# The value product of windowed attention on TensorE: heads inside halves instead of halves inside heads

## The chip, the cores and the metric

The kernel runs on one core of one Trainium2 chip. The metric is the time of one execution in microseconds (us), the median of three runs. A profile was taken of one execution; it lists every instruction of the engines: PE (TensorE, matmuls), PEld (its weight loads), ACT (ScalarE), DVE (VectorE), POOL (GpSimd), and SP (SyncE, which issues the DMAs).

## The reference

Two transformer stacks (each of two layers) lie around one global attention. Layers of the stacks, cut to what matters here:

```python
# x: (4 sequences, 1024 tokens, 128); 8 heads of 64; windows of 64 tokens
q, k, v = split(shift_token(x) @ wqkv, 3)
q, k = rotary_xpos(l2norm(q) * qs, l2norm(k) * ksc)
bk, bv = look_around(bk), look_around(bv)          # window before + own window
sim  = einsum('bhwid,bhwjd->bhwij', bq, bk)        # 64 queries x 128 keys
attn = softmax(where(mask, -max, sim))
out  = einsum('bhwij,bhwjd->bhwid', attn, bv)      # the change is in this product
x = x + out @ wo
x = x + gated_gelu(layernorm(shift_token(x)) @ w1 + b1) @ w2 + b2
# around them:
x = x + 0.5 * stack(layernorm(x))
x = x + attention(layernorm(x))                    # global, one head
x = x + 0.5 * stack(layernorm(x))
```

Every query looks at its own window of 64 tokens and at the one before, so each query has 128 keys.

## The kernel before

The 1024 tokens of a sequence are 8 tiles of 128 tokens; a tile holds two windows. A stack runs 2 layers x 4 sequences x 8 tiles = 64 tiles, and there are two stacks, so 128 tiles pass through the windowed attention. The tiles go through a software pipeline that is written out by hand: `pipeline(engine, step, stack)` calls `step` once for each place, and in one step an engine works on several tiles at different stages. The stages, by how many steps a tile is behind its load: TH (1, transpose of the input h), QKV (2), TQK (4, transposes of k and q, then the scores), ATT (5, transposes of the probabilities and the value product), WO (6, output projection), FFN_IN (7). After each 8 tiles a burst of the FFN runs (L345 on TT and QK, gelu on ACT, L746). The first 8 steps and the last are written out; the others are a loop of 8 steps each (`Fori`), at whose end each engine jumps back.

Within a step the order on each engine is the order of the program text. On PE it is: k_r and q_r transposes (L578 into QK), first half of the probabilities' transposes (TT), output projection of the tile before (L644), QKV product (L345), second half of the probabilities' transposes, mask (L601) and scores of heads 0 to 3 (L611, L615, L618), **the value product (L689)**, scores of heads 4 to 7, transposes of h and h2n (L578 into VB), transposes of o_n (L578 into OB).

The scores: for two pairs of heads each, L611 takes all 128 queries; L615 takes queries 0 to 63 against the tile before (it is left out in the first tile of a sequence, `if i:`), and L618 takes queries 64 to 127. L615 writes output partitions 0 to 63, L618 partitions 64 to 127.

The value product has 16 matmuls a tile. For each head, one matmul gives the 64 queries of the first window (`w` = 0, output partitions 0 to 63, values from `v_prev`) and one the 64 queries of the second (`w` = 1, partitions 64 to 127, values from `v_own`). Each has the 64 columns of the transposed probabilities `pT` as its weights and 64 columns of values as its moving operand. All are float32 and independent; only the last one signals (`s_o`).

`s_o` releases DVE's normalisation o_n (L979), which PE transposes into OB (L578) and ACT copies to oT (L1149 through the helper at L1093) for L644 in the next step. DVE takes the row maximum of the scores (L890, `top`) and makes `shift` (L898) of it, which releases ACT's exponentials (L1099). ACT's order within a step: copies kT and qT, exponentials of heads 4 to 7, copies v_own and pT, squares (L1132), exponentials of heads 0 to 3, copies hT, h2T and oT. GpSimd makes norms (L1238, L1247), k_r (L1242), and the sums q_r (L1252) and k_a (L1254).

Of the kernel before, what the change touches and what calls it, by code (L numbers as in the profile page):

```python
# [25 lines left out]
HEADS = 8  # L26
# [48 lines left out]
def need(eng, sem, count):  # L75

    if not isinstance(count, int) or count > 0:
        eng.wait_ge(sem, count)
# [29 lines left out]
def build(nc, x_in, w_attn, b_attn, kq_gain, v_gain, wqkv, qk_gain, wo_in, ln_gb, w1_in, b1_in, w2_in,  # L108
# [8 lines left out]
    with ExitStack() as ctx:  # L117
        def sb(name, shape, dt=F32):
            return ctx.enter_context(nc.sbuf_tensor(name, shape, dt))
# [54 lines left out]
        v_own = sb("v_own", [P, TILES, INNER])  # L174
        v_prev = sb("v_prev", [P, TILES, INNER])
# [398 lines left out]
        def _(pe):  # L574
# [47 lines left out]
            def step(stack):  # L622
                def f(tile, burst, before):
# [58 lines left out]
                    if t := tile(ATT):  # L682
                        b = t.i % 2
                        pe.wait_ge(s_pTv, t.count())
                        pe.wait_ge(s_pTa, t.count())
                        need(pe, s_xm, t.count(back=1))
                        for hd in range(HEADS):
                            for w, v in ((0, v_prev), (1, v_own)):
                                last = mm(OB[64 * w:64 * w + 64, hd * DH:hd * DH + DH],  # L689
                                          pT[:, hd, 64 * w:64 * w + 64], v[:, t.i, hd * DH:hd * DH + DH],  # L690
                                          start=True, stop=True)
                        last.then_inc(s_o, 1)
# [650 lines left out]
```

## Time and profile before

| | us |
|---|---|
| Median of three runs | 2054.11 |
| Lowest and highest | 2050.95 and 2057.27 |
| The profiled execution's own time | 2050.95 |
| Its span, first to last instruction | 2049.1 |

| engine | busy us | share of the span |
|---|---|---|
| PE | 1697.7 | 83% |
| PEld | 1414.3 | 69% |
| DVE | 1462.1 | 71% |
| ACT | 1236.4 | 60% |
| POOL | 1091.7 | 53% |

Matmuls are pipelined, so a recorded matmul of 0.22 us may be followed by the next one 0.06 us later; what a run of them takes is read from their starts, not from their lengths. A float32 matmul is recorded as two passes with a weight load each. The granted clock of PE was 0.938 of 2.4 GHz over the whole span.

### The profile page before, as it was taken

The numbers are of one execution on the slowest core, as the hardware profiler recorded it, in microseconds if no ns is written. First come the engines' busy times: TensorE is split into PE (matmuls) and PEld (weight loads), VectorE is DVE, ScalarE is ACT, GpSimd is POOL, SyncE is SP. The second block draws the span as 40 slices with busy tenths as digits, with TensorE's granted clock in tenths as the row PEclk, the third lists the DMA queues.
The fourth block names the chain that finished last, engine by engine and source line by source line (L and its number), as shares of the span: only waits on it lengthen the run. The fifth ranks groups of instructions, "written<-read, shape, count | busy, mean of one in ns | idle before, by whom it ended". The sixth has DMA issues, their size and how long they took to land.

```text
span 2049.1 us, 46234 instructions
## 1 busy us (share of the span) xinstructions
PE 1697.7 (83%) x14712; PEld 1414.3 (69%) x14712; DVE 1462.1 (71%) x3770; ACT 1236.4 (60%) x3443; POOL 1091.7 (53%) x1090
## 2 busy tenths in 40 slices
PE   1898989888989899747757749999897899998984
PEld 1687878777878787625535538777786777787873
DVE  6786868676868687455665648878776768787773
ACT  1686868666868686412212328767766767677671
POOL 3774748464848475221131147656666657566650
PEclk9999999999999999968978979999998999999997
DMA  7231212122112121031010032121213121112113
GB/s 251 73 88 39 47 43 55 48 74 62 46 42 49 39 48 34 13 126 42 0 41 20 0 85 49 38 49 36 54 47 84 43 61 43 48 37 51 39 32 105
DMA packets 183658, 111.91 MB, mean 55 GB/s; under 512 B 86720, under 2 KB 164128, under 8 KB 182944
## 3 DMA queue, kind: packets, MB, share of 16 engines
q1 hardware_dynamic: 183456, 109.12, 20.2%
q8 instruction: 138, 2.26, 0.5%
q14 instruction: 64, 0.52, 0.1%
HBM read 43.41 MB, written 23.42 MB: 33 GB/s over the span
## 4 chain that ended last, share of the span: by engine, by line
PE 59%; ACT 16%; DVE 9%; issue 7%; SPq 4%; DMA 3%; POOL 2%; DVEq 0%; ACTq 0%; POOLq 0%
PE QK L345 12%; ACT probs L1099 6%; PE SC L611 6%; PE TT L578 6%; PE OB L689 4%; PE SC L615 4%; PE VB L345 4%; ACT kT L1093 3%; PE TT L345 3%; PE QK L578 3%; PE OB L644 3%; PE SC L601 2%; PE OB L746 2%; PE VB L746 2%; ACT qT L1093 2%
## 5 line engine op out<-in xcount | busy, mean ns | idle before, releaser
L1099 ACT ACTIVATE probs<-SC,shift,qgain 128x128 f32<-128x128 f32 x1024 | 454.5, 457 | 99.6 <-DVE shift L898 99.4
L1225 POOL TENSOR_TENSOR ve<-mv,epsilon 128x1 f32<-128x1 f32 x128 | 24.3, 190 | 554.0 <-DVE mv L942 554.0
L345 PE MATMUL QK<-w_qkv,hT 128*128 128x512 f32 x768 | 224.8, 431 | 65.3 <-ACT qT L1093 27.0
L890 DVE TENSOR_REDUCE top<-SC 128x4 f32<-128x512 f32 x256 | 175.5, 686 | 97.8 <-PE SC L618 96.7
L951 DVE TENSOR_TENSOR rope_c<-QK,rope 128x512 f32<-128x512 f32 x256 | 175.0, 684 | 80.5 <-PE QK L345 78.0
L1093 ACT ACTIVATE kT<-QK 64x512 f32<-64x512 f32 x256 | 152.0, 594 | 120.6 <-PE QK L578 119.1
L345 PEld LDWEIGHTS QK<-w_qkv,hT 128*128 128x128 f32 x768 | 144.9, 203 | 109.9 <-issue 52.9
L578 PE MATMUL TT<-ident,probs 128*128 128x128 f32 x1280 | 194.7, 280 | 30.4 <-ACT probs L1099 23.7
L1238 POOL TENSOR_TENSOR rnorm<-clip,mhalf 128x8 f32<-128x8 f32 x128 | 211.5, 1652 | 10.4 <-DVE clip L907 10.3
L1247 POOL TENSOR_TENSOR qgain<-clip,mhalf 128x8 f32<-128x8 f32 x128 | 209.4, 1636 | 0.6 <-ACT probs L1099 0.4
L1099 ACT ACTIVATION_READ_ACCUMULATOR probs<-SC,shift,qgain 128x1 f32 x1024 | 208.4, 204 | 0.0
L578 PEld LDWEIGHTS TT<-ident,probs 128*128 128x128 f32 x1280 | 155.8, 144 | 70.6 <-issue 23.8
L956 DVE TENSOR_TENSOR rope_s<-QK,rope 128x256 f32<-128x256 f32 x512 | 190.9, 414 | 0.0
L1252 POOL TENSOR_TENSOR q_r<-rope_c,rope_s 128x512 f32<-128x512 f32 x128 | 163.1, 1274 | 50.8 <-DVE rope_s L956 50.8
L611 PE MATMUL SC<-kT,qT 128*128 128x128 f32 x1024 | 169.9, 289 | 0.0
L618 PE MATMUL SC<-kT,qT 128*64 128x128 f32 x1024 | 167.4, 286 | 0.0
L1093 ACT ACTIVATE v_own<-VB 128x512 f32<-128x512 f32 x128 | 76.6, 598 | 149.8 <-PE VB L345 149.8
L611 PEld LDWEIGHTS SC<-kT,qT 128*128 128x128 f32 x1024 | 145.3, 192 | 27.9 <-issue 1.2
L1254 POOL TENSOR_TENSOR k_a<-rope_c,rope_s 128x512 f32<-128x512 f32 x128 | 163.5, 1277 | 0.0
L989 DVE TENSOR_REDUCE norm<-sq 128x16 f32<-128x1024 f32 x128 | 154.6, 1208 | 4.6 <-ACT sq L1132 4.6
L644 PE MATMUL OB<-w_o,oT 128*128 128x128 f32 x1024 | 146.7, 289 | 8.4 <-DMA w_o<-wo_in 6.0
L1132 ACT ACTIVATE sq<-QK 128x1024 f32<-128x1024 f32 x128 | 131.1, 1025 | 29.0 <-DVE rope_s L956 28.8
(141 smaller groups left out, 4371.6 us busy)
## 6 DMA issues: line engine op xcount, KB each, us to landing
v_prev<-v_own SPq DMA_DIRECT2D x256, 128.0 KB, 2.3
x_att<-stream SPq DMA_DIRECT2D x128, 64.0 KB, 2.1
h<-stream SPq DMA_DIRECT2D x256, 32.0 KB, 1.8
stream<-x_new SPq DMA_DIRECT2D x32, 256.0 KB
w_qkv<-qkv_d SPq DMA_DIRECT2D x3, 1536.0 KB, 7.5
h<-x_mid SPq DMA_DIRECT2D x128, 32.0 KB
h<-x_mid SPq DMA_DIRECT2D x128, 31.8 KB
rope<-rope_d SPq DMA_DIRECT2D x24, 128.0 KB, 3.3
```

The lines of the kernel that those rows point to most:

```text
L345: last = mm(dst, fr(left(a)), fr(right(b)), start=(k == 0), stop=(k == 2))
L578: return nc.tensor.transpose(dst, src, ident[:])
L611: last = mm(sc[:, c, :, 0, :], qT[:, b, c, :], kT[:, b, c, :, 0:64], start=False, stop=True, skip_group_check=True)
L618: last = mm(sc[64:128, c, :, 1, :], qT[:, b, c, 64:128], kT[:, b, c, :, 64:128], start=False, stop=True, skip_group_check=True)
L644: last = mm(OB[:, 0:DIM], oT[:, c, :], w_o[:, c, :], start=(c == 0), stop=(c == PAIRS - 1))
L890: v.tensor_reduce(top[:, t.i % 2, 4 * half:4 * half + 4], SC[:, half * 512:half * 512 + 512].rearrange("q (h k) -> q h k", h=4), AX, ALU.m ...
L951: v.tensor_tensor(qk(rope_c[:])[:, m], src, rope[:, i, m, 0:1, :].to_broadcast([P, HEADS, DH]), ALU.mult)
L956: last = v.tensor_tensor(qk(rope_s[:])[:, m, :, a:a + 32], src[:, :, o:o + 32], sin[:, :, a:a + 32].to_broadcast([P, HEADS, 32]), ALU.mult)
L1093: return nc.scalar.activation(dst, src, ACT.Copy)
L1099: last = nc.scalar.activation(probs[:, b, hd, :], SC[:, hd * P:hd * P + P], ACT.Exp, bias=shift[:, b, hd:hd + 1], scale=qgain[:, b, hd:hd ...
L1238: g.tensor_tensor(rnorm[:, b, :], clip2[:, b, 8:16], mhalf[:, 0:8], ALU.pow).then_inc(s_rn, 1)
L1247: g.tensor_tensor(qgain[:, b, :], clip2[:, b, 0:8], mhalf[:, 0:8], ALU.pow).then_inc(s_qg, 1)
```

## The change

The two loops around the matmul of L689 change places. The 16 matmuls of a tile, their operands and their results are the same; the order is now all 8 heads of the first window, then all 8 heads of the second. The waits ahead and the signal behind stay where they are.

```diff
                         need(pe, s_xm, t.count(back=1))
-                        for hd in range(HEADS):
-                            for w, v in ((0, v_prev), (1, v_own)):
+                        for w, v in ((0, v_prev), (1, v_own)):
+                            for hd in range(HEADS):
                                 last = mm(OB[64 * w:64 * w + 64, hd * DH:hd * DH + DH],
                                           pT[:, hd, 64 * w:64 * w + 64], v[:, t.i, hd * DH:hd * DH + DH],
                                           start=True, stop=True)
                         last.then_inc(s_o, 1)
```

PE's order before, from the scores of heads 0 to 3 to the scores of heads 4 to 7 in an ordinary step (the pair of rows of L689 stands there 8 times; OB is the output, pT the weights):

```order
L611 MATMUL SC<-kT,qT 128x2x64 x2
L615 MATMUL SC<-kT,qT 64x2x64 x2
L618 MATMUL SC<-kT,qT 64x2x64 x2
L689 MATMUL OB<-v_prev,pT 64x64
L689 MATMUL OB<-v_own,pT 64x64
...
L611 MATMUL SC<-kT,qT 128x2x64 x2
L615 MATMUL SC<-kT,qT 64x2x64 x2
L618 MATMUL SC<-kT,qT 64x2x64 x2
```

And the same place now:

```order
L611 MATMUL SC<-kT,qT 128x2x64 x2
L615 MATMUL SC<-kT,qT 64x2x64 x2
L618 MATMUL SC<-kT,qT 64x2x64 x2
L689 MATMUL OB<-v_prev,pT 64x64 x8
L689 MATMUL OB<-v_own,pT 64x64 x8
L611 MATMUL SC<-kT,qT 128x2x64 x2
L615 MATMUL SC<-kT,qT 64x2x64 x2
L618 MATMUL SC<-kT,qT 64x2x64 x2
```

The eight matmuls into partitions 64 to 127 moved behind the eight into partitions 0 to 63; nothing else on PE moved, and no other engine's order changed.

## Rows read from the trace of the kernel before

**Rows 1.** The page's chain that ended last, by engine, share of the span.
```profile
PE 59%; ACT 16%; DVE 9%; issue 7%; SPq 4%; DMA 3%; POOL 2%; DVEq 0%; ACTq 0%; POOLq 0%
```

**Rows 2.** Lines of PE by shape: form, count | busy us, mean ns | idle.
```profile
L689 PE MATMUL OB<-v_prev,pT 128*64 128x64 f32 x2048 | 143.0, 223 | 1.5 <-issue 1.5
L689 PE MATMUL OB<-v_own,pT 128*64 128x64 f32 x2048 | 140.3, 222 | 0.0
```

**Rows 3.** Timeline of PE, ordinary tile: start us, us, engine, line, what.
```profile
613.07 0.32 PE L615 MATMUL SC<-kT,qT 128*64 128x128 f32 x1
613.09 0.32 PE L618 MATMUL SC<-kT,qT 128*64 128x128 f32 x1
613.23 0.27 PE L615 MATMUL SC<-kT,qT 128*64 128x128 f32 x1
...
613.56 0.22 PE L689 MATMUL OB<-v_prev,pT 128*64 128x64 f32 x1
613.57 0.22 PE L689 MATMUL OB<-v_own,pT 128*64 128x64 f32 x1
...
614.45 0.22 PE L689 MATMUL OB<-v_own,pT 128*64 128x64 f32 x1
614.60 0.49 PE L611 MATMUL SC<-kT,qT 128*128 128x128 f32 x2
```

**Rows 4.** Timeline of PE, first tile of a sequence.
```profile
146.00 0.24 PE L689 MATMUL OB<-v_prev,pT 128*64 128x64 f32 x1
...
146.16 0.27 PE L618 MATMUL SC<-kT,qT 128*64 128x128 f32 x1
146.16 0.27 PE L689 MATMUL OB<-v_prev,pT 128*64 128x64 f32 x1
...
146.37 0.22 PE L689 MATMUL OB<-v_own,pT 128*64 128x64 f32 x1
146.38 0.27 PE L689 MATMUL OB<-v_prev,pT 128*64 128x64 f32 x1
...
147.07 0.40 PE L689 MATMUL OB<-v_own,pT 128*64 128x64 f32 x4
```

**Rows 5.** Chain of waits in time, one step: start us, us, what.
```profile
658.95 1.63 PE QK L345 x6
...
663.18 0.93 PE OB L689 x32
```

**Rows 6.** Timeline of PE and ACT at the end of that step.
```profile
665.55 0.60 PE L578 MATMUL OB<-ident,o_n 128*128 128x128 f32 x4
...
666.31 0.62 ACT L1093 ACTIVATE oT<-OB 128x512 f32<-128x512 f32 x1
...
668.01 0.60 ACT L1093 ACTIVATE qT<-QK 128x512 f32<-128x512 f32 x1
...
668.71 0.71 PE L345 MATMUL QK<-w_qkv,hT 128*128 128x512 f32 x2 [0.35 <-issue]
```

**Rows 7.** Timeline of PE and ACT, the last tile of a stack.
```profile
2003.80 0.66 PE L578 MATMUL OB<-ident,o_n 128*128 128x128 f32 x4 [0.58 <-DVE o_n L979]
...
2004.49 0.60 ACT L1093 ACTIVATE oT<-OB 128x512 f32<-128x512 f32 x1 [0.96 <-PE OB L578]
```

**Rows 8.** Timeline of PE and ACT, a step with ACT late.
```profile
635.65 0.60 PE L578 MATMUL OB<-ident,o_n 128*128 128x128 f32 x4
...
636.91 0.62 ACT L1093 ACTIVATE oT<-OB 128x512 f32<-128x512 f32 x1
```

**Rows 9.** Timeline of ACT, a step with an FFN burst.
```profile
676.72 1.28 ACT L1158 ACT_TABLE_LOAD   x1
```

**Rows 10.** Timeline of PE, a step that ends in the loop's jump.
```profile
1350.27 1.09 PE L578 MATMUL QK<-ident,k_r 128*128 128x128 f32 x4 [3.08 <-issue]
```

**Rows 11.** Timeline of DVE and POOL at the end of the step.
```profile
666.13 0.77 DVE L898 SCALAR_TENSOR_TENSOR shift<-top,qgain 128x4 f32<-128x4 f32 x1
...
666.84 1.28 POOL L1254 TENSOR_TENSOR k_a<-rope_c,rope_s 128x512 f32<-128x512 f32 x1
```

## The prediction, made before the changed kernel ran

> **What bounds the kernel now.** I read the page first, then the chain of waits, then the grouped lines of TensorE, then the timeline of single steps. The chain runs through PE for 59% of the span and ACT is next with 16% [rows 1], so the kernel is mostly a queue of matmuls, one pass of the pipeline per tile ("a step"), with 128 attention tiles in all. The value product of line 689 appears on that chain: in the step from 658.95 to 668.71 it is a single piece of 0.93 us of PE time [rows 5].
>
> The grouped lines show how that piece is made. A float32 matmul of this line is recorded as two passes; 8 heads give 16 passes a tile for v_prev and 16 for v_own, x2048 of each over 128 tiles [rows 2]. The busy time of each half is 140 to 143 us, that is 1.1 us a tile each, and if they ran one after the other they would need 2.2 us a tile, while the chain has 0.93. They run beside each other: in the ordinary tile v_prev starts at 613.56 and v_own at 613.57, on the two halves of the array's columns (output partitions 0 to 63 and 64 to 127), and the 16th v_own pass starts at 614.45, so a pass of one half takes (614.45 - 613.57) / 15 = 0.0587 us [rows 3]. 32 passes pass in the time of 16.
>
> **What decides whether they still overlap.** The change issues all 16 v_prev passes, then all 16 v_own passes. Everything hangs on how far ahead of a busy half the other half may start. Two places of the trace tell it.
> - L615 (left half, two matmuls, 4 passes) stands wholly in front of L618 (right half, 4 passes), yet L618 starts at 613.09, 0.02 behind L615's first pass, with L615's second at 613.23 [rows 3]. So a start may go past 3 waiting passes.
> - In the 14 pipelined first tiles of a sequence L615 is left out, and the left half is free for v_prev while L618 holds the right half. v_prev does not run away. Its third pass (head 1) starts at 146.16, together with the third of L618's four: in front of it in the program then wait one L618 pass and both passes of v_own's head 0, which is 3. Its fifth (head 2) starts at 146.38, just behind v_own's first pass at 146.37: 3 wait again [rows 4]. Both times it had to wait until exactly 3 earlier passes were left.
>
> So my model: the order of issue is kept, and each half holds one running pass and 3 waiting ones. Under it v_own's first pass can be taken when the last v_prev pass enters the queue of its half, at the start of v_prev's 13th pass, 12 x 0.0587 = 0.70 us after the first. Before, it started with it. Its weights are then not loaded ahead: L615's second pass, after such a start, came 0.16 behind the first [rows 3], where a pass of that width has 0.11 (two of v_own's 0.0587), so 0.05 more. The last pass of line 689 starts 0.70 + 0.05 = **0.75 us later per tile**. The next matmul, L611, starts 0.15 behind it as now (614.60 against 614.45) [rows 3], because it takes the whole width.
>
> Bounds of that step: nothing, if the queue takes 16 passes and both halves start together; 16 x 0.0587 + 0.05 = 0.98 if v_own waits for all of v_prev. I take 0.75, which is what both places agree on. In the 14 first tiles v_prev may start under L618 unhindered: 13 passes from 146.00 put v_own's first effective start at about 146.77 and its last at 147.65, where now the last of the four in the merged row from 147.07 starts at 147.25 [rows 4]; 0.40 more.
>
> The Trainium skill (TensorE: Matmul & The Clock Gate, Part 3, on packing small matmuls) says that TensorE pulls weight loads ahead within a 64-deep window, and that matmuls themselves are strictly in program order in start and end. By the window alone 32 passes with their weight loads would just fit and the change would cost nothing; by strict order the two halves would barely touch and 0.98 would hold. The trace agrees with neither in full: L618 started before L615's second pass.
>
> **What of the 0.75 us reaches the end.** The change adds and removes no instruction: 16 matmuls a tile before and after, no DMA, no wait. Behind line 689 on PE stand the scores of the next tile's second half (L611 to L618), two transposes, the four of o_n, then k_r, q_r, the probabilities and the output projection; all come 0.75 later. Ahead of the next QKV product stands ACT: copies oT, kT and qT, back to back, qT ending at 668.61 and QKV starting at 668.71 [rows 6]. PE waits 0.35 there, but for that copy, so this wait is no slack. The slack is where ACT takes over: the o_n transposes end at 665.55 + 0.60 = 666.15 and oT starts at 666.31 [rows 6]. Where ACT stood idle (the last tile of each stack) oT starts at 2004.49, 0.03 behind the transposes' end at 2003.80 + 0.66 [rows 7]; with 0.04 for it, ACT itself was 0.12 late in this step, with the exponentials that start from the scores ahead of line 689. An ordinary step then grows by 0.75 - 0.12 = 0.63.
>
> I took that gap (end of the o_n transposes to start of oT) for all 128 tiles:
> - 59 steps, gap up to 0.17: 59 x 0.63 = 37.2 us.
> - 19 steps, gap 0.21 to 0.29, so some 0.55 each: 10.5.
> - 11 steps, gap 0.31 to 0.49, some 0.42 each: 4.6.
> - 13 steps with ACT really late, as at 636.91 against 635.65 + 0.60 = 636.25, gap 0.66 [rows 8]: 1.6 together.
> - 14 first tiles of a sequence, 0.40 less their gap: 1.8.
> - 12 steps that end in the loop's jump, where PE stands still for 3.08 us between the o_n transposes and k_r [rows 10]. The other engines are done by then, so the jump only comes later: 7 x 0.75, and some 0.53 in the 5 where DVE is late with o_n: 7.9.
>
> The sum is 63.6 us. The 15 steps with an FFN burst are among the first four lines: there oT is followed by the table load of 1.28 us at 676.72 [rows 9] and the gelu, so the same gap counts. The middle stage (global attention) doesn't run line 689.
>
> The profiled execution took 2050.95 us (its span 2049.1), so it becomes some 2115; the median of the three runs, 2054.11, is 3.2 higher. **Forecast: 2118 us, +64, or 3.1%.** A measurement of this kernel tells about 0.3% (6 us) from no change.
>
> **The rivals.**
> - *No slower (the other side).* If one half's queue, or a window in front of both, takes 16 passes or more, v_own starts 0.01 behind v_prev as now and every term is nothing: 2054. For it: L618 past L615. Against it: v_prev in the first tile waited with its half of the array free, which a deep queue would not have made it do [rows 4]. It decides from 16 passes of lookahead on. 8%.
> - *A deeper queue than counted, or more cover.* With 7 waiting passes instead of 3 the cost per tile is 0.52, and the same list gives 37 us: 2091. For it: the first tile shows the rule where waits of v_own lie between; a run of 16 for one half has no row. 12%.
> - *No overlap at all.* v_own starts behind v_prev's last pass, 0.98 a tile; the list gives 92 us: 2146. Against it: L615 and L618. 13%.
> - *A collision of DVE with GpSimd.* DVE's shift, four numbers a row, starts at 666.13, takes 0.77 us and ends just when GpSimd goes from q_r to k_a, at 666.84 [rows 11]: it seems to be held while GpSimd adds. 0.75 later it arrives at 666.88, with k_a, 1.28 long, just begun. Held to k_a's end at 668.12 instead of 666.90, it would bring norm, hT and so the QKV product up to 1.22 later instead of 0.63; I take the middle, 0.9. In the 89 steps of the first three lines that makes 80, with the last three lines 91 us: 2145; but a step that is longer lets GpSimd fall ahead again, so I expect it in a third of the steps, most of it under ACT's 0.63. 11% for it ruling.
>
> My forecast has 54%; 2% is left for faster, should DVE be held by GpSimd less often than now. Without the slower half of the unlikely cases the range is **2087 to 2148**: it takes in the bounds 0.52 and 0.98 per tile and leaves out no change and the mixture of the last two rivals. Slower by over 0.3%: 54 + 12 + 13 + 11 = 90%; within 0.3%: 8%; faster: 2%.
>
> **What the profile of the changed kernel would show.** In an ordinary tile: v_prev passes alone, 0.0587 apart, then v_own's first 0.70 us behind v_prev's first, beside the last 3 or 4 of them; its last start 1.63 behind v_prev's first instead of 0.89; L611 0.15 later. The chain's piece of line 689 grows from 0.93 to about 1.7. PE's wait before the QKV product stays near 0.35, ordinary steps last 10.4 us instead of 668.71 - 658.95 = 9.76 [rows 5, 6]. The steps where ACT was late hardly move. The forecast is wrong if v_own starts with v_prev (then nothing changes), or if steps grow by clearly more than line 689 does; then the third or the fourth rival holds, and the length of shift tells which.

## The result

| | before | after |
|---|---|---|
| Median, us | 2053.27 (4 runs) | 2111.43 (4 runs) |
| Lowest and highest, us | 2050.95 and 2057.27 | 2105.78 and 2113.18 |
| Span of the profiled execution, us | 2049.1 | 2108.0 |
| PE busy, us | 1697.7 | 1782.1 |
| Granted clock of PE over the span | 0.938 | 0.939 |

The changed kernel is slower: ratio 1.0277, 95% interval 1.0257 to 1.0298; between the medians of the table lie 58.2 us. The forecast was 2118, 64 us slower, with a range of 2087 to 2148.

The page's chain that ended last, by engine, of the kernel after [rows 1 before]:

```profile
PE 69%; DVE 9%; issue 8%; ACT 7%; DMA 3%; SPq 3%; POOL 2%; DVEq 0%; POOLq 0%; ACTq 0%
```

PE went from 59% to 69% and ACT from 16% to 7%: of the two engines that shared the chain, PE has pushed ACT off much of it.

The lines of PE by shape, after (form, count | busy us, mean ns | idle) [rows 2 before]:

```profile
L689 PE MATMUL OB<-v_own,pT 128*64 128x64 f32 x2048 | 146.6, 225 | 0.0
L689 PE MATMUL OB<-v_prev,pT 128*64 128x64 f32 x2048 | 140.4, 222 | 1.5 <-issue 1.5
```

The counts are what they were, and the busy time is within 6.3 us of it for either half. Nothing in this view says that 58 us are gone; what changed is *when* the passes start. The table above has a sign of it: PE's busy time as a whole rose by 84.4 us, since time in which both halves work counts once there. Where it comes from, the timeline shows. The value product of an ordinary tile after, timeline of PE (start us, us, engine, line, what) [rows 3 before]:

```profile
663.88 0.92 PE L689 MATMUL OB<-v_prev,pT 128*64 128x64 f32 x13
664.58 0.27 PE L689 MATMUL OB<-v_own,pT 128*64 128x64 f32 x1
664.63 0.22 PE L689 MATMUL OB<-v_prev,pT 128*64 128x64 f32 x1
...
664.81 0.92 PE L689 MATMUL OB<-v_own,pT 128*64 128x64 f32 x13
...
665.66 0.71 PE L611 MATMUL SC<-kT,qT 128*128 128x128 f32 x4
```

12 passes of v_prev go alone; v_own's first starts at 664.58, 0.70 us after v_prev's first and with v_prev's 13th (the last of the row of x13 from 663.88). The last three of v_prev run beside the first passes of v_own, and then 13 of v_own go alone (the row of x13 from 664.81). Of 32 passes only the middle overlaps.

The same value product in the chain of waits (start us, us, what), with the end of its step [rows 5 before]:

```profile
659.81 1.64 PE QK L345 x6
...
664.06 1.67 PE OB L689 x32
...
670.21 1.64 PE QK L345 x6
```

1.67 us against 0.93 before, +0.74. From QKV product to QKV product it is 670.21 - 659.81 = 10.40 us, against 9.76. Timeline of PE, ACT, DVE and POOL at the end of that step [rows 6 and 11 before]:

```profile
667.17 0.60 PE L578 MATMUL OB<-ident,o_n 128*128 128x128 f32 x4
667.22 1.28 POOL L1254 TENSOR_TENSOR k_a<-rope_c,rope_s 128x512 f32<-128x512 f32 x1
...
667.75 0.77 DVE L898 SCALAR_TENSOR_TENSOR shift<-top,qgain 128x4 f32<-128x4 f32 x1
667.80 0.60 ACT L1093 ACTIVATE oT<-OB 128x512 f32<-128x512 f32 x1
...
670.21 0.47 PE L345 MATMUL QK<-w_qkv,hT 128*128 128x512 f32 x1 [0.24 <-issue]
```

The transposes of o_n end at 667.17 + 0.60 = 667.77 and oT starts at 667.80, 0.03 behind, where before it was 0.16. ACT now waits for PE in each ordinary step.

Where the difference between the two traces lies, step by step, in the same classes as in the prediction. The bursts of the FFN have a line of their own here; in the prediction they stood among the other lines, all but one within the first three.

| steps | forecast | measured |
|---|---|---|
| gap up to 0.17 | } | 50 steps, +30.5 |
| gap 0.21 to 0.29 | } 52.3 | 14 steps, +6.3 |
| gap 0.31 to 0.49 | } | 10 steps, +3.2 |
| FFN bursts | } | 14 steps, +7.5 |
| ACT really late | 1.6 | 12 steps, +0.9 |
| first tiles of a sequence | 1.8 | 14 steps, +1.0 |
| steps with the loop's jump | 7.9 | 12 steps, +6.6 |
| from the first stack's last tile to the second stack's first | 0 | +2.1 |
| sum | 63.6 | 57.9 |

The sum of the right column is taken before rounding; with 1.0 us at both ends of the program it makes the spans' 58.9. The split is rougher than the sum, as it depends on where one step is said to end. Cut at the start of the o_n transposes, the bursts have 6.1 us and the steps with the jump 7.7; cut at the start of the QKV product, 9.7 and 5.9.

### The profile page after: what moved, and what is told of

The parts are those of the page before. It is cut to its first block, busy times and chain, and to the rows that moved or that the text cites. A ratio compares the mean times of both kernels' runs of the same rounds, so it can differ in the third digit from the quotient of the medians.

```text
span 2108.0 us, 46234 instructions
## 1 busy us (share of the span) xinstructions
PE 1782.1 (85%) x14712; PEld 1504.1 (71%) x14712; DVE 1462.3 (69%) x3770; ACT 1256.6 (60%) x3443; POOL 1091.2 (52%) x1090
## 3 DMA queue, kind: packets, MB, share of 16 engines
q8 instruction: 138, 2.26, 0.5%
## 4 chain that ended last, share of the span: by engine, by line
PE 69%; DVE 9%; issue 8%; ACT 7%; DMA 3%; SPq 3%; POOL 2%; DVEq 0%; POOLq 0%; ACTq 0%
PE QK L345 12%; PE OB L689 9%; PE SC L611 6%; PE TT L578 6%; PE SC L615 5%; PE VB L345 4%; PE QK L578 4%; PE OB L644 4%; PE TT L345 3%; PE SC L601 3%; ACT probs L1099 2%; PE OB L746 2%; PE VB L746 2%; PE OB L578 2%; PE VB L578 2%
## 5 line engine op out<-in xcount | busy, mean ns | idle before, releaser
L1238 POOL TENSOR_TENSOR rnorm<-clip,mhalf 128x8 f32<-128x8 f32 x128 | 211.5, 1653 | 12.7 <-DVE clip L907 12.4
L611 PE MATMUL SC<-kT,qT 128*128 128x128 f32 x1024 | 169.0, 288 | 0.0
L618 PE MATMUL SC<-kT,qT 128*64 128x128 f32 x1024 | 166.6, 285 | 0.0
L611 PEld LDWEIGHTS SC<-kT,qT 128*128 128x128 f32 x1024 | 144.3, 191 | 27.5 <-issue 0.6
```

The source lines that it names most:

```text
L611: last = mm(sc[:, c, :, 0, :], qT[:, b, c, :], kT[:, b, c, :, 0:64], start=False, stop=True, skip_group_check=True)
L1238: g.tensor_tensor(rnorm[:, b, :], clip2[:, b, 8:16], mhalf[:, 0:8], ALU.pow).then_inc(s_rn, 1)
```

## The experiments

In the first four the theory is that of the prediction: the order of issue is kept, and passes of one half may start past at most three waiting passes of the other. Each is made from the kernel before, unless its text says otherwise.

**1. Blocks of two heads per half.**

```diff
-                        for hd in range(HEADS):
-                            for w, v in ((0, v_prev), (1, v_own)):
+                        for hd, w, v in [(hd, w, v) for at in range(0, HEADS, 2)
+                                         for w, v in ((0, v_prev), (1, v_own)) for hd in range(at, at + 2)]:
```

> The value product of line 689 in blocks of two heads: 4 passes for v_prev, 4 for v_own, and so on. Theory (three waiting passes of one half may be passed over by the other half, a fourth may not): v_own's first pass starts beside v_prev's first, as with alternating heads; first to last start of line 689 stays 0.89 us, the time stays within 0.3% of the kernel before. Rival A (a half can only start once the other half's run is done or nearly done, whatever its length): about 3 passes more per tile, 0.2 us, some 6 us in all or more. Rival B (the queue is much deeper, and v_own was late in the changed kernel for another reason, such as its own operands): no change here either, and none in blocks of four.

Measured: 2053.94 us, ratio 1.0004 (0.9984 to 1.0025). Timeline of PE in an ordinary tile, the start of the value product and the matmul behind it:

```profile
648.87 0.22 PE L689 MATMUL OB<-v_prev,pT 128*64 128x64 f32 x1
648.88 0.26 PE L689 MATMUL OB<-v_own,pT 128*64 128x64 f32 x1
...
649.95 0.71 PE L611 MATMUL SC<-kT,qT 128*128 128x128 f32 x4
```

Two heads are four passes: one runs, three wait, and v_own's first pass starts 0.01 behind v_prev's. The order within the blocks is the change's order. It costs 0.04 us a tile (649.95 - 648.87 = 1.08 up to L611, against 1.04 before [rows 3]), which my expectation had at nothing, and none of it reaches the end: an ordinary step lasts 9.78 us, and the time is unchanged. So it isn't the alternation of single heads that the kernel before needs.

**2. Blocks of four heads.** The same edit with 4 in place of 2.

> The same in blocks of four heads, 8 passes each. Theory: v_own's first pass starts when v_prev's fifth does, 4 x 0.0587 = 0.235 us late; with the weights not loaded ahead each time a half has run dry (0.05, up to three times) the last start of line 689 comes 0.24 to 0.38 later than with alternating heads. Of this 0.12 is hidden behind ACT in an ordinary step, so steps of 9.77 become 9.9 to 10.03 and the whole kernel is 12 to 25 us (0.6 to 1.2%) slower than before. Rival A (no overlap of runs): 0.98 per tile as for blocks of eight, 58 us or more. Rival B (deeper queue): nothing.

Measured: 2077.50 us, ratio 1.0105 (1.0070 to 1.0139). Timeline of PE, ordinary tile:

```profile
657.29 0.45 PE L689 MATMUL OB<-v_prev,pT 128*64 128x64 f32 x5
657.53 0.27 PE L689 MATMUL OB<-v_own,pT 128*64 128x64 f32 x1
...
657.75 0.28 PE L689 MATMUL OB<-v_own,pT 128*64 128x64 f32 x2
657.82 0.27 PE L689 MATMUL OB<-v_prev,pT 128*64 128x64 f32 x1
...
658.11 0.27 PE L689 MATMUL OB<-v_own,pT 128*64 128x64 f32 x1
...
658.72 0.71 PE L611 MATMUL SC<-kT,qT 128*128 128x128 f32 x4
```

The rule can be read three times in one tile. v_own's first starts at 657.53, with v_prev's 5th of 8: three wait. v_prev's 9th starts at 657.82, beside v_own's 5th (the two of the row from 657.75 are its 4th and 5th), and not at 657.76, when its half came free: three wait. v_own's 9th starts at 658.11, with v_prev's 13th: three wait. The whole takes 657.29 to 658.72, or 1.43 us, against 613.56 to 614.60, or 1.04, before [rows 3]: +0.39, and ordinary steps last 10.03 us, +0.26. Had seven passes been able to wait, v_own's first would have started with v_prev's first, and nothing would have shown here; the second rival of the prediction falls.

**3. The other half first.**

```diff
-                        for hd in range(HEADS):
-                            for w, v in ((0, v_prev), (1, v_own)):
+                        for w, v in ((1, v_own), (0, v_prev)):
+                            for hd in range(HEADS):
```

> All eight heads of v_own first, then all eight of v_prev. Theory: the mirror image: v_prev's first pass starts 0.70 us behind v_own's first, the piece grows by 0.74 per tile as in the changed kernel, and in the first tile of a sequence, where v_prev could start early under L618, it now can't: there the growth is 0.74 instead of 0.40. Whole kernel 55 to 65 us slower than before. Rival B (v_own itself is late for its operands, not for the order): v_own starts when it does now in the changed kernel and both halves end later, or v_prev overlaps in full and the growth is less.

Measured: 2114.97 us, ratio 1.0299 (1.0255 to 1.0343). Timeline of PE, ordinary tile:

```profile
663.63 0.92 PE L689 MATMUL OB<-v_own,pT 128*64 128x64 f32 x13
664.33 0.27 PE L689 MATMUL OB<-v_prev,pT 128*64 128x64 f32 x1
...
665.41 0.71 PE L611 MATMUL SC<-kT,qT 128*128 128x128 f32 x4
```

A mirror image, to 0.01 us. The first tile of a sequence came out as expected too: v_prev can no longer start early under L618, and the step of that tile, from QKV product to QKV product, lasts 680.54 - 670.12 = 10.42 us where the changed kernel has 680.24 - 670.21 = 10.03. It isn't v_own, its buffer or the side of the array that is slow, but the length of the run.

**4. Half of the heads left out.** How much would PE gain if this product cost half?

```diff
-                        for hd in range(HEADS):
+                        for hd in range(HEADS if t.it is None and t.c == 0 else HEADS // 2):
```

> Order as in the kernel before, but heads 4 to 7 of the value product are left out in all tiles except the first of each stack, so those heads' output is stale. PE has 0.47 us less to do per tile. Theory (ACT stands 0.12 us behind PE in an ordinary step, through the exponentials, hT, h2T and oT): an ordinary step goes from 9.77 to 9.65 and no lower, the gap from the end of the o_n transposes to oT grows from 0.16 to about 0.5, the whole kernel gains 10 to 18 us (0.5 to 0.9%). Rival (PE alone sets the steps): 0.47 in nearly each of 128 tiles, 45 to 55 us faster.

Measured: 2013.84 us, ratio 0.9833 (0.9773 to 0.9894). The four runs lie far apart, from 2002.36 to 2030.27, and the profiled one is the fastest; why the others took longer isn't shown. The gain is about 38 us where 10 to 18 were expected, and it isn't where it was expected. Timeline of PE and ACT at the end of an ordinary step:

```profile
623.84 0.46 ACT L1099 ACTIVATE probs<-SC,shift,qgain 128x128 f32<-128x128 f32 x1 [0.51 <-DVE shift L898]
...
624.68 0.60 PE L578 MATMUL OB<-ident,o_n 128*128 128x128 f32 x4
...
625.90 0.62 ACT L1093 ACTIVATE oT<-OB 128x512 f32<-128x512 f32 x1
```

The gap is 0.62 instead of 0.16, and ordinary steps still last 9.77 us: the 0.47 us that PE saved is spent in waiting for ACT. What bounds the kernel before in an ordinary step is the round that ends with ACT's copies, 9.77 us, with PE's own order 0.12 behind it. ACT isn't busy through all of that round: before its exponentials it waits 0.51 us for DVE's shift, which waits for the scores of heads 0 to 3. These stand ahead of line 689, so line 689 isn't part of this round. That is why work added to line 689 costs nearly in full and work taken away from it brings nothing in an ordinary step; my expectation had put the floor 0.12 lower, on the wrong engine. The gain came in the 12 steps that hold the loop's jump, 14.5 us on average before and 10.5 here, from the start of the o_n transposes to the next. The waits of PE, kernel before and then this one (engine, line, waited for: us in total, times, longest us):

```profile
PE QK L578 <- issue: 38.6, 12, 3.8
PE QK L345 <- ACT qT L1093: 27.0, 45, 1.5
```

```profile
PE QK L345 <- ACT qT L1093: 60.6, 103, 1.5
...
PE QK L578 <- issue: 0.4, 2, 0.2
```

The standstill of 3.1 us at the jump [rows 10] is gone, 38.6 us in 12 places. And so are packets of the queue that fetches instructions (queue, kind: packets, MB, share); the page of before, then of this kernel:

```profile
q8 instruction: 138, 2.26, 0.5%
```

```profile
q8 instruction: 26, 0.43, 0.1%
```

112 packets fewer over 12 jumps, about nine a jump, of 16.4 KB each (2.26 MB / 138). In the trace of the kernel before nine packets start between the jump at 1346.1 and the one at 1446.6: two around the standstill, at 1347.1 and 1350.6, and the others spread over the round. With half of the heads left out none starts between 181 and 776 us. PE's body of one loop round has 1,816 instructions in the kernel before (852 matmuls and as many weight loads) and in the changed one, 1,560 here. So a new theory, J: from each jump on PE fetches its body again, and stands still until the start of it is there, unless the body is short enough. The Trainium skill (Runtime: NRT & Kernel Launch, Instruction fetch mechanics) says that instructions come in blocks of 16 KiB, 256 of them, and that a taken branch whose target isn't in the current window of two pages waits until it has been fetched. The packets' size agrees with the first, and the standstill with the second where the body has 1,816 instructions. The body of 1,560 is far longer than two such blocks as well, and its jump takes 0.21 us and fetches nothing; there the measurement decides.

**5. and 6. No jump on PE.** The two pipeline loops of PE are written out, those of the other engines stay; once from the kernel before and once from the changed kernel.

```diff
-def pipeline(eng, step, stack):
+def pipeline(eng, step, stack, unrolled=False):
...
-    with eng.Fori(1, ITERS) as it:
-        for j in range(TILES):
-            step(tile_of(it, j), burst_of(it, j), burst_of(it, j - 1))
+    if unrolled:
+        for it in range(1, ITERS):
+            for j in range(TILES):
+                step(tile_of(it, j), burst_of(it, j), burst_of(it, j - 1))
+    else:
+        with eng.Fori(1, ITERS) as it:
...
-            pipeline(pe, step(0), 0)
+            pipeline(pe, step(0), 0, unrolled=True)
```

> The kernel before, with the two pipeline loops written out on PE alone (7 x 8 steps each instead of a loop of 8), all other engines looping. Half of the value product's heads left out had taken 3.4 us off each of the 12 loop jumps of PE and nothing off ordinary steps. Theory J (that was the jump itself: PE's code of 1,819 instructions a round has to be fetched again at each jump, and a shorter body is not): without jumps the 12 steps that stood still for 3.1 to 3.8 us shrink by that, ordinary steps stay at 9.77, the kernel gains 35 to 45 us (1.7 to 2.2%). Rival K (the missing matmuls freed those steps for another reason, such as the queue behind the burst): nothing changes without jumps, or the stall moves to another place.

> The changed kernel (all v_prev, then all v_own), with PE's two loops written out. Theory: the jumps and the order are independent costs: against the written-out kernel with alternating heads it is slower by 50 to 62 us, as with loops, about 12 of the 0.75 us per jump step now counted as ordinary ones; against the kernel before 10 to 22 us slower. Rival: the jumps hid part of the order's cost (or the order part of the jumps'), then the difference between the two written-out kernels is 70 us or more, or 40 or less.

Measured, in the same comparison: 2015.16 us from the kernel before, ratio 0.9816 (0.9794 to 0.9838), and 2058.64 from the changed one, 1.0035 (1.0021 to 1.0050), both against the kernel before. The first is 36 us faster than the kernel before with the same work on every engine, and **the fastest full version of this study**. Timeline of PE and ACT at a place where the loop jumped (the line numbers are 5 higher):

```profile
684.08 0.66 PE L583 MATMUL OB<-ident,o_n 128*128 128x128 f32 x4
...
684.57 0.60 PE L583 MATMUL QK<-ident,k_r 128*128 128x128 f32 x4
...
685.61 0.62 ACT L1098 ACTIVATE oT<-OB 128x512 f32<-128x512 f32 x1
```

k_r's transpose follows 0.49 behind, without a wait, where it stood at 1350.27 with 3.08 of idle time ahead [rows 10]. The 12 steps shrink from 14.5 us on average to 10.7. The written-out body is fetched as well, as the page's queue shows:

```profile
q8 instruction: 113, 1.85, 0.4%
```

These packets come one after the other all through the two stacks, and PE doesn't stand still for them. So it isn't the fetching that costs 3 us, but that at the jump PE waits for it.

The standstill had a second price, in PE's clock. Stretches of the kernel before, ahead of the jump at 1346.1 and from the end of its standstill on (us, length, busy us and instructions of PE, PEld, DVE, ACT and POOL, granted clock of PE, DMA share, GB/s):

```profile
1340.00:1346.00 6.00, 5.20 (x65) 4.17 (x65) 5.20 (x11) 4.75 (x15) 5.92 (x6) 1.00 0.27 61
1350.20:1356.20 6.00, 5.93 (x24) 5.66 (x25) 1.70 (x7) 3.54 (x11) 0.60 (x2) 0.50 0.03 6
```

Behind the standstill the granted clock was 0.50, that is 1.2 GHz instead of 2.4, and k_r's four transposes took 1.09 us [rows 10] where they take 0.60 in the rows above. In the kernel before this happened behind all 12 standstills, each time for 3.4 or 6.8 us. Unrolled, the clock stayed at 1.00 behind k_r's transposes at 684.57.

The second gave a miss: I expected 50 to 62 us between the two unrolled kernels, and there are 43.5. The rival on record had named 40 or less, or 70 or more, and wasn't met either; the lower side was nearer. The difference lies in the second stack. From its first to its last o_n transposes the changed order costs 31.1 us with the loops and 18.1 without; in the first stack it is 24.8 and 23.5. My reading of it: at a jump ACT, DVE and GpSimd finish all that they have, so the steps behind it began with PE late and each microsecond of PE counted. Without it ACT is the one that comes out of the FFN burst late, and the later value product is covered: in the rows above oT starts at 685.61, 0.87 us behind the transposes' end at 684.08 + 0.66 = 684.74. Three steps of the second stack that had held a jump, from the start of the o_n transposes to the next, show it; length and gap in the unrolled kernel of before and then in the changed one: 11.48 (0.87) against 10.89 (0.53); 10.99 (0.87) against 10.89 (0.53); 11.15 (0.87) against 10.90 (0.54). The same three steps of the looped pair had grown by 2.29, 0.94 and 1.65 us. The clock has a part in the first and the third of these: behind their jumps it was at 0.50 for 3.4 us in the kernel before and for 6.8 in the changed one. No run tests this reading by itself.

**7. A body 24 instructions shorter.** Some waits of PE that an earlier one already covers are dropped, for example:

```diff
                         if t2 := tile(QKV + 1):
-                            pe.wait_ge(s_rot, t2.count())
                             pe.wait_ge(s_sq, t2.count())
```

> The kernel before without waits of PE that an earlier wait of the same step already covers (some 50 of 1,819 instructions of a round). Theory J with a limit by whole blocks of code: if the limit of the body lies near 1,790, the jumps shrink from 3.4 to 0.2 us and the kernel gains 35 to 45 us; if it lies lower (1,563 was short enough), nothing changes by more than 0.3%. The waits themselves cost nothing measurable, since PE's queue is filled ahead.

The edit took out 24 instructions of a round, not the 50 or so that I expected.

Measured: 2050.10 us, ratio 0.9994 (0.9979 to 1.0009). PE's branches still take 3.3 to 3.8 us, the queue still has 138 packets. A body of 1,792 is not short enough.

**8. Regrouped scores.** The half-width scores of heads 4 to 7 move right behind those of heads 0 to 3.

```diff
                         scored(t, 0)
+                        scored(t, 1, 'narrow')
...
-                        scored(t, 1)
+                        scored(t, 1, 'wide')
```

> The kernel before with the scores of heads 4 to 7 split: their half-width matmuls (L615, L618) directly behind those of heads 0 to 3, then the value product, then their full-width ones (L611). PE changes between full and half width twice less a step, some 0.2 us. Theory (ACT bounds an ordinary step, PE stands 0.12 us behind it, as the run with half the heads showed: 9.77 with 0.47 less on PE): ordinary steps stay at 9.77; only the 12 jump steps gain 0.2 each; within 0.3% of the kernel before, or up to 6 us slower where o_n, which now comes 0.45 later, makes its transposes wait. Rival (PE bounds): 0.2 in 110 steps, 22 us faster.

Measured: 2055.43 us, ratio 1.0016 (1.0003 to 1.0028). Ordinary steps last 9.78 us with a gap of 0.23 instead of 0.16: PE is 0.07 us earlier against ACT, less than the 0.2 that I had put on it, and it brings nothing. That agrees with experiment 4, but with so small a saving it is a weak test of it.

**9. and 10. Where the standstill sets in.** Heads left out as in experiment 4, but one or two of them; `HEADS // 2` is 7 or 6.

> Head 7 of the eight is left out of the attention step from the second tile of each stack on (its context columns keep what stood there), which cuts the PE body of one loop round from 1,816 to about 1,752 instructions. Theory J (the jump's stall is the refetch of instructions that no longer lie in the instruction memory, and ends once the body is short enough): if the limit lies above 1,752, PE's branch drops from 3.3-3.8 us to about 0.2 us at all jumps and the DMA queue that fetches instructions falls from 138 packets to 26; if it lies between 1,560 and 1,752, branch and packets stay. Rival (the stall is the branch's own cost or the other engines' arrival, not the length): the branch shrinks in proportion to the body, by a few per cent, or not at all, in this run and in the next alike. Both: ordinary steps stay at 9.77 us, since ScalarE's round sets them.

> Heads 6 and 7 are left out in the same way; the PE body of one round is about 1,688 instructions. Theory J: the branch is either at 3.3-3.8 us or at about 0.2 us, nothing between, and the packets of the fetching queue go with it (138 or 26, or a step of 8 per jump); with the run of seven heads and that of four (1,560: 0.21 us) this brackets the length at which the stall sets in. Time: about 2053 us where the stall stays, about 2015 where it is gone. Rival (in proportion to the length): a branch of about 3 us and a time of 2045-2053. Ordinary steps 9.77 us in both.

Measured, one run each beside a run of 2060.98 of the kernel before: 2026.49 with seven heads, 2003.34 with six. With six (1,688 instructions in the first stack's body, 1,691 in the second's) every loop's branch takes 0.21 to 0.24 us, and the queue has 28 packets. With seven I had named two outcomes and got neither, or both. The page's queue:

```profile
q8 instruction: 83, 1.36, 0.3%
```

And the timeline of PE at a jump of the first stack, then at one of the second:

```profile
293.27 0.63 PE L578 MATMUL QK<-ident,k_r 128*128 128x128 f32 x4
...
1429.29 0.63 PE L578 MATMUL QK<-ident,k_r 128*128 128x128 f32 x4 [3.16 <-issue]
```

All six jumps of the first stack are free (0.21 to 0.25 us in the branch) and all six of the second stand still (3.4 to 3.8), with bodies of 1,752 and 1,755 instructions. 83 - 28 = 55 packets over six jumps are about nine a jump again. It is all or nothing per jump, which is theory J; a cost in proportion to the length falls. Whether the three instructions decide, or the place of each loop against the fetched blocks, isn't told apart here. What is shown is the bracket: free up to 1,691, standing at 1,792 and more, and at about 1,750 one loop each way. The lengths are counted in the traces, from jump to jump.

## Why the prediction came out as it did

*How far ahead the other half may start: right.* v_own's first pass was to come 0.70 behind v_prev's first, and came 0.70 behind. The last pass of line 689 was to start 1.63 behind the first instead of 0.89; it starts at 664.81 + 12 x 0.0587 = 665.51, 1.63 behind 663.88. L611 was to follow 0.15 later and starts at 665.66. Experiments 1 to 3 bear the rule out with other block lengths: 0.04, 0.39 and 0.74 us a tile for runs of 4, 8 and 16 passes. It was a rule read from two places of the trace, and the one that carried it was the first tile [rows 4], where an idle half did *not* take work that stood ready.

*First tiles: right per tile, too high in the sum.* Timeline of PE, first tile of a sequence, after [rows 4 before]:

```profile
673.80 0.32 PE L618 MATMUL SC<-kT,qT 128*64 128x128 f32 x1
673.91 0.24 PE L689 MATMUL OB<-v_prev,pT 128*64 128x64 f32 x1
...
674.22 0.63 PE L689 MATMUL OB<-v_prev,pT 128*64 128x64 f32 x8
674.63 0.27 PE L689 MATMUL OB<-v_own,pT 128*64 128x64 f32 x1
...
674.86 0.92 PE L689 MATMUL OB<-v_own,pT 128*64 128x64 f32 x13
```

v_prev runs freely under L618, and v_own starts at its 13th pass, 0.72 after the first; the product takes 0.40 us more, as forecast. But it reached the end of the step with 1.0 us over the 14 instead of 1.8, since in these steps ACT is later than in others.

*What reaches the end: right in the ordinary step.* 0.63 forecast, 10.40 - 9.77 = 0.63 measured; the slack of 0.12 was ACT's. Over the 50 steps of that class it was 0.61 on average. That PE's wait ahead of the QKV product would stay near 0.35 was slightly off: it is 0.24, because the output projection in front of it moved by 0.75 and ACT's copies by 0.63.

*The term that was mis-sized: the steps that wait for something else.* The first three lines of the list gave 52.3 us, and 47.4 came (43 to 49, by where a step is cut). I had taken one gap for all of them, at the end of the o_n transposes, and forgotten those in which a wait stands *behind* it. The waits of PE, after (before: 14.2, 12.7 and 6.0 us in the same rows' totals):

```profile
PE TT L345 <- DVE act L1009: 11.1, 14, 1.2
PE QK L345 <- DMA w_qkv<-qkv_d: 9.8, 2, 5.1
PE OB L644 <- DMA w_o<-wo_in: 4.5, 2, 2.3
```

The two loads of weights alone take up 2.9 + 1.5 = 4.4 us of the delay: the longer steps beside a load cover more of it. Between the two layers of the first stack the QKV product had waited 6.48 us for its weights, and now waits 4.69, timeline of PE before and after:

```profile
426.92 2.90 PE L345 MATMUL QK<-w_qkv,hT 128*128 128x512 f32 x6 [6.48 <-DMA w_qkv<-qkv_d]
...
438.83 2.90 PE L345 MATMUL QK<-w_qkv,hT 128*128 128x512 f32 x6 [4.69 <-DMA w_qkv<-qkv_d]
```

That step is 1.67 us *shorter* than before, where I had counted 0.63 longer. The FFN's activations cover another 3.1 us in 14 waits. Against that stand 2.1 us between the stacks that I had at nothing, and jump steps that cost 6.6 instead of 7.9; singly they changed by anything from -1.1 to +2.3 us. That scatter goes with the clock. In five of the 12 steps it stood at 0.50 for equally long in both kernels, and they grew by 0.1 to 0.9 us, 0.57 on average, close to the 0.66 of the forecast. In four it stood there for 6.8 us instead of 3.4, and they grew by 1.4 to 2.3; in three it was the other way round, or it didn't fall at all, and they shrank by 0.7 to 1.1. The prediction had no term for it; over the 12 it nearly cancelled, which is luck.

*The rivals.* No slower: fell with the time itself. A deeper queue: fell with v_own's start, 0.70 behind, and with experiment 2. No overlap: fell with the timeline (664.58, not 664.82). The collision of DVE with GpSimd is there but didn't rule. In the ordinary step shift again takes 0.77 us and ends at 668.52, with k_a's end at 668.50; before, it ended with q_r [rows 11]. A shift that meets neither takes 0.16, as the other one of the same tile, which lies beside GpSimd's power of 8 columns (664.39 to 666.03). Timeline of DVE:

```profile
665.22 0.16 DVE L898 SCALAR_TENSOR_TENSOR shift<-top,qgain 128x4 f32<-128x4 f32 x1
```

What kept the price at nothing there was GpSimd: counted from the QKV product of its step, k_a starts at 667.22 - 659.81 = 7.41 us now and at 666.84 - 658.95 = 7.89 before [rows 5, 11], since a longer step lets GpSimd catch up, as the text on this rival had half expected. So shift meets k_a in its middle and not at its start. In twelve steps of 10.56 to 10.62 us shift did arrive with k_a, as the rival had it, and took 1.24 to 1.30 us. Timeline of DVE and POOL in one of them:

```profile
224.04 1.29 POOL L1254 TENSOR_TENSOR k_a<-rope_c,rope_s 128x512 f32<-128x512 f32 x1
...
224.08 1.27 DVE L898 SCALAR_TENSOR_TENSOR shift<-top,qgain 128x4 f32<-128x4 f32 x1
```

It ends at 225.35, k_a at 225.33. Such a step lasts 0.2 us more than an ordinary one, some 2 us in all twelve. That GpSimd *holds* DVE is only argued from such pairs of ends; no run takes it away.

*What I had taken as given.* I saw the standstill of 3.08 us at the jump and used it as a place that "only comes later". That was fair for the forecast, but it was worth more than anything else that I tried on the whole kernel (36 us, experiment 5), and I didn't ask what it was.

## What to carry to other kernels

Where narrow matmuls of two halves of the array are to run side by side, count in passes (a float32 matmul is two here) and keep a run for one half to four; of the longer runs measured here, 8 and 16, only the ends overlap. The busy times and counts of the lines won't show it, the engine's busy time as a whole may. Other widths and types weren't measured. Before costing an edit, ask per step which wait comes last *behind* the edit too, weight loads above all; and before hoping for a gain, see which engine is next, and by how much. And when a loop shows a standstill at its jump that nothing releases, look at the queue that fetches instructions and at the length of the body: here writing the loop out on one engine was worth 1.8%.

## What the hardware showed that was not expected

- A half of the array takes passes past three waiting ones of the other half and no more: seen in the first tiles, and with runs of 4, 8 and 16 passes, where the other half's first pass started 0.01, 0.24 and 0.70 us behind. The Trainium skill (TensorE: Matmul & The Clock Gate, Part 3) has matmuls strictly in program order in their starts; here L618 starts ahead of earlier passes of L615 [rows 3], and v_own's first ahead of v_prev's last three. The measurement decides.
- PE's jump over a body of 1,792 to 1,819 instructions costs 3.3 to 3.8 us in the branch (3.1 us between matmuls), and 0.21 to 0.25 over one of 1,560 to 1,691. About nine packets of 16.4 KB are fetched in each round of the former and none in those of the latter. The 113 packets of the written-out loops cost no standstill.
- Behind a standstill of some 3 us PE's granted clock fell from 1.00 to 0.50 for 3.4 or 6.8 us, in the kernel before at every one of the 12 jumps.
